# Attention scores and maxima as couples of 64-row products on the two halves of the array

## The diff under test

The high and low parts of the queries are kept with one 512-column chunk of two on partitions 0 to 63 and the other on 64 to 127; keys stand on both halves. Every product of scores and maxima is over 64 rows, and comes in couples, one on each half of the array, into two banks. The scores of a step are four couples (ones x negated maxima, high x high, low x high, high x low) in place of four products; the maxima of a head are 32 couples in place of 64 products. The maxima use the high parts alone. A couple takes two places of the ring at once. The low parts of the keys reach the other half by a DMA. VectorE sums three tiles of 16 (before: four), GpSimd 13.

```diff
-SUM_DVE = (2, 5, 8, 12)
+SUM_DVE = (3, 7, 11)
...
-        qhh = [sb(f"qhh{s}", [P, N], F32R, at=att) for s in range(2)]
-        qlm = [sb(f"qlm{s}", [DH + 1, N], F32R, at=att) for s in range(2)]
-        klh = [sb(f"klh{s}", [P, N], F32R, at=att) for s in range(2)]
-        kh1 = [sb(f"kh1{s}", [DH + 1, N], F32R, at=att) for s in range(2)]
+        qh = [sb(f"qh{s}", [P, N // 2], F32R, at=att) for s in range(2)]
+        ql = [sb(f"ql{s}", [P, N // 2], F32R, at=att) for s in range(2)]
+        kh = [sb(f"kh{s}", [P, N], F32R, at=att) for s in range(2)]
+        kl = [sb(f"kl{s}", [P, N], F32R, at=att) for s in range(2)]
+        nm = [sb(f"nm{s}", [P, N // 2], F32R, at=att) for s in range(2)]
+        one = sb("one", [P, P], F32R, at=att)
...
-                tiles = [("max", j) for j in range(done, upto)]
+                couples = [("max", k) for k in range(done, upto)]
+                head = couples[:-1][:1]
+                middle = couples[1:-1]
+                tail = couples[-1:]
                 if g in outs:
-                    tiles += [("out", 2 * (g - 1)), ("out", 2 * (g - 1) + 1)]
+                    tail += [("out", 2 * (g - 1)), ("out", 2 * (g - 1) + 1)]
                 if g in turns:
-                    tiles.append(("turn_h", g - TURN_GROUP))
-
-                n = len(tiles)
-                cut0 = (n + 1) // 3
-                cut1 = cut0 + n // 3
+                    tail.append(("turn_h", g - TURN_GROUP))
+
                 if g + 1 < GROUPS:
-                    order += tiles[:cut0] + [("scores", 2 * g + 2)] + tiles[cut0:cut1] + [("scores", 2 * g + 3)] + tiles[cut1:]
+                    order += head + [("scores", 2 * g + 2)] + middle + [("scores", 2 * g + 3)] + tail
...
             def store_max(s):
-                sp.dma_start(qlm[s][DH:DH + 1, :].bitcast(F32).rearrange("o (t p) -> o t p", p=P),
-                             nmx[:].bitcast(F32)).then_inc(mrow, 16)
+                for e in range(2):
+                    sp.dma_start(nm[s][e * DH:e * DH + 1, :].bitcast(F32).rearrange("o (t p) -> o t p", p=P),
+                                 nmx[e * (KT // 2):(e + 1) * (KT // 2), :].bitcast(F32)).then_inc(mrow, 16)
+
+            def double_low(G, s):
+
+                sp.wait_ge(pj_dve, G * QK_ITEMS + QK_ITEMS)
+                for e in range(2):
+                    to, src = (kl[s][half(o), :].bitcast(F32).rearrange("p (c e n) -> p c e n", e=2, n=T)[:, :, e, :] for o in (e, 1 - e))
+                    sp.dma_start(to, src).then_inc(kl_in[s], 16)
...
                 for i in range(QK_ITEMS):
-                    cols = slice(i * T, (i + 1) * T)
+                    e, cols = i % 2, slice(i * T, (i + 1) * T)
+                    q, k = half(e), half(1 - e)
                     ps = psum[:, bank + i, :]
                     act.wait_ge(pj_full, G * QK_ITEMS + i + 1)
-                    act.activation(qhh[s][0:DH, cols], ps[0:DH], ACT.Identity, bias=bqk_h[s][0:DH, 0:1])
-                    act.activation(klh[s][DH:P, cols], ps[DH:P], ACT.Identity, bias=bqk_h[s][DH:P, 0:1]).then_inc(pj_hi, 1)
+                    act.activation(qh[s][q, couple_columns(i)], ps[q], ACT.Identity, bias=bqk_h[s][q, e:e + 1])
+                    act.activation(kh[s][k, cols], ps[k], ACT.Identity, bias=bqk_h[s][k, e:e + 1]).then_inc(pj_hi, 1)
                     act.wait_ge(pj_hi, G * QK_ITEMS + i + 1)
-                    act.activation(qhh[s][DH:P, cols], qhh[s][0:DH, cols], ACT.Copy).then_inc(pj_dup, 1)
+                    act.activation(kh[s][q, cols], kh[s][k, cols], ACT.Copy).then_inc(pj_dup, 1)
...
             def proj_qk(G, s, i, bank=S_BANK):
-                cols = slice(i * T, (i + 1) * T)
+                e, cols, pair_cols = i % 2, slice(i * T, (i + 1) * T), couple_columns(i)
+                q, k = half(e), half(1 - e)
                 ps = psum[:, bank + i, :]
                 dve.wait_ge(pj_hi, G * QK_ITEMS + i + 1)
-                dve.tensor_copy(kh1[s][0:DH, cols], klh[s][DH:P, cols])
-                dve.scalar_tensor_tensor(qlm[s][0:DH, cols], ps[0:DH], bqk_h[s][0:DH, 0:1], qhh[s][0:DH, cols], ALU.add, ALU.subtract)
-                dve.scalar_tensor_tensor(klh[s][0:DH, cols], ps[DH:P], bqk_h[s][DH:P, 0:1], klh[s][DH:P, cols], ALU.add, ALU.subtract).then_inc(pj_dve, 1)
+                dve.scalar_tensor_tensor(ql[s][q, pair_cols], ps[q], bqk_h[s][q, e:e + 1], qh[s][q, pair_cols], ALU.add, ALU.subtract)
+                dve.scalar_tensor_tensor(kl[s][k, cols], ps[k], bqk_h[s][k, e:e + 1], kh[s][k, cols], ALU.add, ALU.subtract).then_inc(pj_dve, 1)
...
-            def max_tile(rb, i, j):
-                ps = ring_wait(rb, i)
-                dve.tensor_reduce(mx4[:, j // CHUNKS, j % CHUNKS:j % CHUNKS + 1], ps, AX_X, ALU.max).then_inc(ring_free, 1)
+            def max_couple(rb, r, k):
+                qt, c = divmod(k, CHUNKS)
+                for e in range(2):
+                    ps = ring_wait(rb, r + e)
+                    dve.tensor_reduce(mx4[:, e, qt, c:c + 1], ps, AX_X, ALU.max).then_inc(ring_free, 1)
...
-            def max_tile(rb, r, s, j):
-
-                qt, c = divmod(j, CHUNKS)
-                ps = ring_slot(rb, r)
-                pe.matmul(ps, qhh[s][:, qt * P:(qt + 1) * P], klh[s][:, c * T:(c + 1) * T],
-                          start=True, stop=True).then_inc(ring_full, 1)
+            def couple_product(banks, s, k):
+
+                qt, c = divmod(k, CHUNKS)
+                for e in range(2):
+                    mm = pe.matmul(banks[e], qh[s][half(e), qt * P:(qt + 1) * P], kh[s][half(e), c * T:(c + 1) * T], start=True, stop=True)
+                return mm
+
+            def max_couple(rb, r, s, k):
+
+                couple_product([ring_slot(rb, r + e) for e in range(2)], s, k).then_inc(ring_full, 2)
...
                 keys = slice(kt * P, (kt + 1) * P)
-                for j in range(2):
-                    cols = slice((2 * cp + j) * T, (2 * cp + j + 1) * T)
-                    ps = psum[:, S_BANK + 2 * (t % 2) + j, :]
-                    pe.matmul(ps, klh[s][:, keys], qhh[s][:, cols], start=True, stop=False)
-                    mm = pe.matmul(ps, kh1[s][:, keys], qlm[s][:, cols], start=False, stop=True)
+                cols = slice(cp * T, (cp + 1) * T)
+                parts = ((one[:], nm[s]), (kh[s][:, keys], qh[s]), (kl[s][:, keys], qh[s]), (kh[s][:, keys], ql[s]))
+                for n, (left, right) in enumerate(parts):
+                    for e in range(2):
+                        mm = pe.matmul(psum[:, S_BANK + 2 * (t % 2) + e, :], left[half(e)], right[half(e), cols],
+                                       start=(n == 0), stop=(n == len(parts) - 1))
                 mm.then_inc(s_full, 1)
```

More of the change, by code:

```diff
@@ L156, in adaln_block @@
         hT = sb("hT", [P, HALVES, N], at=att)
-        qhh = [sb(f"qhh{s}", [P, N], F32R, at=att) for s in range(2)]
-        qlm = [sb(f"qlm{s}", [DH + 1, N], F32R, at=att) for s in range(2)]
-        klh = [sb(f"klh{s}", [P, N], F32R, at=att) for s in range(2)]
-        kh1 = [sb(f"kh1{s}", [DH + 1, N], F32R, at=att) for s in range(2)]
+        qh = [sb(f"qh{s}", [P, N // 2], F32R, at=att) for s in range(2)]
[4 more added lines that the diff above has]
+        one = sb("one", [P, P], F32R, at=att)
         vv = sb("vv", [P, KT, P], at=att)
-        wqk_h = [sb(f"wqk{s}", [P, HALVES, P], at=att) for s in range(2)]
+        wqk_h = [sb(f"wqk{s}", [P, HALVES, 3 * DH], at=att) for s in range(2)]
         wv_p = sb("wv_p", [P, HALVES, P], at=att)
-        bqk_h = [sb(f"bqk{s}", [P, 1], at=att) for s in range(2)]
+        bqk_h = [sb(f"bqk{s}", [P, 2], at=att) for s in range(2)]
         wo_p = sb("wo_p", [P, D], at=att)
@@ L170, in adaln_block @@
         oT = sb("oT", [P, N], at=att)
-        mx4 = sb("mx4", [P, KT, CHUNKS], at=att)
+        mx4 = sb("mx4", [P, 2, KT // 2, CHUNKS], at=att)
         mx1 = sb("mx1", [P, KT], at=att)
@@ L265, in adaln_block @@
         pj_full, pj_hi, pj_dup, pj_dve = sem("pj_full"), sem("pj_hi"), sem("pj_dup"), sem("pj_dve")
+        kl_in = [sem(f"kl_in{s}") for s in range(2)]
         ring_full, ring_free = sem("ring_full"), sem("ring_free")
@@ L309, in max_places @@
                 weight[g] = 3
-            return [-(-RING_MAX * sum(weight[:g + 1]) // sum(weight)) for g in range(GROUPS)]
+            return [-(-COUPLES * sum(weight[:g + 1]) // sum(weight)) for g in range(GROUPS)]
         FIRST, MIDDLE, BRIDGE, LAST = 0, 1, 2, 3
@@ L355, in places @@
                 return 2 if j == TWINS - 1 else 1
-            return int(kind in ("max", "sum", "out", "proj_v"))
+            if kind == "max":
+                return 2
+            return int(kind in ("sum", "out", "proj_v"))
         def pair_plan(which):
@@ L376, in place, with half, couple_columns @@
             return [r for k, _, r in PLAN[which][hh] if k == kind][-1]
+        def half(e):
+            return slice(e * DH, (e + 1) * DH)
+        def couple_columns(i):
+            return slice(i // 2 * T, (i // 2 + 1) * T)
```

(59 more changed lines are left out.)

## The program it belongs to

```python
h = NUM_HEADS                                    # 16, ATTN_DIM 64
q = _split_heads(x @ Wq + bq, h)
k = _split_heads(x @ Wk + bk, h)
v = _split_heads(x @ Wv + bv, h)
scale = 1.0 / jnp.sqrt(jnp.float32(ATTN_DIM))
pattern = jnp.einsum('bhid,bhjd->bhij', k, q) * scale
prob = jax.nn.softmax(pattern, axis=-2)
out = jnp.einsum('bhis,bhid->bhsd', prob, v)
```

## The kernel as it stood

| | |
|---|---|
| time, median of 3 | 4837.88 us (4835.5 to 4839.3) |
| the profiled execution's time | 4833.63 us |
| its span | 4831.8 us |
| TensorE busy, of the span | 4504.0 us (93%) |
| VectorE busy | 3447.5 us (71%) |
| GpSimd busy | 2736.8 us (57%) |
| ScalarE busy | 2191.5 us (45%) |
| granted TensorE clock, mean | 0.977 |

### Profiler output for the unedited kernel

The page is one execution under the profiler, slowest core; times in us unless marked ns, Lnnn a source line. Parts: engine busy times, 40 slices in busy tenths (PEclk is TensorE's granted clock), DMA queues, the critical chain, the costliest instruction groups (busy, mean ns, idle before and its releaser), DMA issues.

```text
span 4831.8 us, 57873 instructions
## 1 busy us (share of the span) xinstructions
PE 4504.0 (93%) x21400; PEld 2750.5 (57%) x21400; DVE 3447.5 (71%) x4562; ACT 2191.5 (45%) x3523; POOL 2736.8 (57%) x1202
## 2 busy tenths in 40 slices
PE   7999999999999999999999999858999896989898
PEld 5555555555555555555555555426777665767575
DVE  6888878878788788787888887465655454566455
ACT  5434444434444444444444444315565443555442
POOL 3666656566555565565565666705666233666432
PEclk9999999999999999999999999979999998999999
DMA  2000000000000000000000000010000100000001
GB/s 65 1 5 4 2 5 1 5 5 1 5 4 2 5 1 5 5 1 5 4 2 5 3 2 2 1 57 1 0 1 1 36 1 18 1 1 1 1 1 35
DMA packets 58327, 36.26 MB, mean 8 GB/s; under 512 B 33684, under 2 KB 56168, under 8 KB 58088
## 3 DMA queue, kind: packets, MB, share of 16 engines
q1 hardware_dynamic: 58088, 33.02, 2.4%
HBM read 28.54 MB, written 4.19 MB: 7 GB/s over the span
## 4 chain that ended last, share of the span: by engine, by line
POOL 48%; issue 26%; PE 11%; DVE 8%; ACT 4%; POOLq 1%; DMA 0%; DVEq 0%; SPq 0%; ACTq 0%
POOL accp L738 36%; POOL lp L760 4%; PE psum L1627 3%; POOL accp L734 3%; PE psum L1756 2%; POOL rnorm L750 2%; POOL qk_u L755 2%; PE psum L1769 2%; DVE ssq L1227 1%; ACT lp L941 1%; PE psum L1673 1%; ACT qk_sq L925 1%; DVE qk_w L1239 1%; POOL ug_l L788 1%; DVE lneg L1253 1%
## 5 line engine op out<-in xcount | busy, mean ns | idle before, releaser
L738 POOL TENSOR_TENSOR accp<-accp,prob 128x1024 f32<-128x1024 f32 x640 | 1593.7, 2490 | 712.1 <-ACT prob L895 675.1
L895 ACT ACTIVATE prob<-psum 128x1024 f32<-128x1024 f32 x1024 | 1041.4, 1025 | 1559.6 <-PE psum L1478 1400.0
L1124 DVE TENSOR_REDUCE mx<-psum 128x1 f32<-128x512 f32 x1984 | 1276.3, 684 | 383.9 <-PE psum L1449 338.5
L1489 PE MATMUL psum<-prob,vv 128*64 128x512 f32 x4096 | 991.6, 605 | 0.0
L1477 PE MATMUL psum<-qhh,klh 128*128 128x512 f32 x2048 | 826.1, 403 | 14.0 <-DVE klh L1087 11.8
L1478 PE MATMUL psum<-qlm,kh 65*128 65x512 f32 x2048 | 814.0, 397 | 0.0
L1449 PE MATMUL psum<-klh,qhh 128*128 128x512 f32 x1984 | 710.1, 419 | 30.5 <-DVE mx L1124 27.2
L1449 PEld LDWEIGHTS psum<-klh,qhh 128*128 128x128 f32 x1984 | 346.3, 189 | 430.6 <-DVE mx L1124 272.2
L1489 PEld LDWEIGHTS psum<-prob,vv 128*64 128x64 f32 x4096 | 248.4, 136 | 511.3 <-issue 433.6
L1477 PEld LDWEIGHTS psum<-qhh,klh 128*128 128x128 f32 x2048 | 390.4, 191 | 178.3 <-issue 69.7
L1147 DVE TENSOR_TENSOR accd<-accd,prob 128x1024 f32<-128x1024 f32 x192 | 421.6, 2196 | 22.5 <-ACT prob L895 21.3
(11 more groups left out here) (194 smaller groups left out, 6451.4 us busy)
## 6 DMA issues: line engine op xcount, KB each, us to landing
rot_l<-const_rot SPq DMA_DIRECT2D x2, 2048.0 KB, 8.7
out<-lpT SPq DMA_DIRECT2D x32, 128.0 KB, 1.7
wqkv_l<-L_ffn_wqkv SPq DMA_DIRECT2D x4, 768.0 KB, 9.7
w_l<-L_ffn_w SPq DMA_DIRECT2D x4, 618.0 KB
wqk<-L_attn_Wq SPq DMA_DIRECT2D x32, 64.0 KB, 2.0
wqk<-L_attn_Wk SPq DMA_DIRECT2D x32, 64.0 KB, 2.0
wv_p<-L_attn_Wv SPq DMA_DIRECT2D x16, 128.0 KB, 2.2
wo_p<-L_attn_Wo SPq DMA_DIRECT2D x16, 128.0 KB, 2.0
```

Of the source, the lines that this page charges most:

```text
L738: pool.tensor_tensor(acc_p[cp][:], first[:], prob[kt % PRING][:], ALU.add).then_inc(pool_sum, 1)
L895: act.activation(prob[t % PRING][:], psum[:, S_BANK + 2 * (t % 2):S_BANK + 2 * (t % 2) + 2, :].rearrange("p a b -> p (a b)"), ACT.Exp, sca ...
L1124: dve.tensor_reduce(mx4[:, j // CHUNKS, j % CHUNKS:j % CHUNKS + 1], ps, AX_X, ALU.max).then_inc(ring_free, 1)
L1489: mm = pe.matmul(psum[j * DH:(j + 1) * DH, O_BANK, :], vv[:, kt, s * DH:(s + 1) * DH], prob[t % PRING][:, j * T:(j + 1) * T], start=(kt == ...
```

## On the chip

Faster: a run takes 2.4% less time than it did.

The changed kernel took 4723.2 us (median of four runs, 4718.1 to 4724.3) against 4836.7 us in the same series: ratio 0.9763, 95% interval 0.9746 to 0.9780, so 113.5 us faster. Its profiled execution has a span of 4721.0 us.

What follows compares the result with a forecast made beforehand. The prediction took TensorE to bound the attention stage; from 4838 us it took 118 for couples and 15 for head starts, added 30 for new waiting, and forecast 4735 us, range 4630 to 4870.

Steps and rivals of the forecast that it cites:

- The gains (couples and head starts): Attention stage: score and maxima products made as couples save 118 us, a cast gone from each projection saves 15.
- the new waiting: Attention stage: couples needing two of three ring banks free wait for VectorE's reductions and adds, 1 us a head, +30.
- -3.9 us a head: Attention stage: scores cost 2.8 us a head more, maxima 6.7 less; taken as -118 us over 32 heads.
- TensorE bounds the stage: Attention stage: TensorE is busy 2593.8 of 2700 us, VectorE 2146.1, GpSimd 1614.7.
- A couple costs 0.255 us: Score and maxima products: two 64-row products overlap, but not for nothing, against 0.233 us if the overlap were perfect.
- The price of 0.265 us for two: Later stage: eight 64-row products on alternating halves, 0.133 us each, read as an imperfect overlap.
- Two adds fewer on VectorE: Attention sums: two adds of 2.2 us a head go, without counted gain, since VectorE isn't the bound on average.
- GpSimd's two more adds: Attention sums: the two adds more a head on GpSimd fit into its idle time, at no counted cost.
- The start of each head: Head starts: a VectorE cast goes from each of a head's four projections, 0.5 us a head, -15 in all.

## Afterwards

### Why the prediction was right or wrong

The main cause of the measured 113 us is that two 64-row products on the two halves of the array take the time of one, so that the 64 maxima products of a head take 32 slots in place of 64. With VectorE's reductions cut to 64 of 512 columns in both kernels, the change took 4613.5 us and the kernel before 4819.4: 206 us, with the moved sums in it. With both products of each maxima couple on one half, the change took 4923.5 us, 200 more. Of the 206, some 92 are given back, since VectorE hands the banks back too late: its full reductions cost the changed kernel 110 us and the kernel before 18. How much is given back depends on where VectorE's adds stand: the couples with the old sums brought only 48 us.

The forecast, 4735 us with a range of 4630 to 4870, held the 4723 us, but by luck its total came so close. The gains (couples and head starts), put at 133 us together, measured 206, and the new waiting, put at 30, measured 92: errors of 73 and 62 us against each other. A slip stands in the sum as well: -3.9 us a head over 32 heads is -126 and not -118, which would have made the forecast 4727 us.

- *TensorE bounds the stage, and maxima in half the slots are the gain*: right. The tests with short reductions and with one half of the array show it.
- *A couple costs 0.255 us, so -118 us*: mis-sized. Score couples start 0.23 us apart, as single 128-row products do, and so do maxima couples whose banks are free. The term measured up to 206 us (the starts of the heads and the moved sums are in that figure), near the 231 us of 992 slots of 0.233 us. The price of 0.265 us for two was the mean over a whole stretch of eight 64-row products of the later stage, and that mean hid a complete overlap. The single records of the kernel before start two and two, 7 ns apart; from one two to the next it is 0.320, 0.216 and 0.216 us, and 0.313 from the last to what follows (medians of 128 such stretches, which differ by a few ns). In the middle of the stretch two thus take 0.216 us, what the prediction had worked out for one alone (0.22). The rest is a dear start and a dear end of the stretch.
- *New waiting for banks, 1 us a head, +30 us*: right mechanism, mis-sized threefold. It is 92 us. The step that failed was to weigh VectorE by its share of the stage (2146 of 2700 us busy) and call it no bound on average. Intervals of three couples took 5.05 us where short reductions gave 4.61; those of two couples took 4.36 with full reductions and 4.37 with short ones. The longest stand behind the sums' reciprocals, which keep VectorE for 3.36 us each: 6.19 us in place of 5.26 with short reductions.
- *Two adds fewer on VectorE lie off the path*: wrong. With the couples and the old tiles (2, 5, 8, 12) the kernel took 4789.4 us, so 66 of the 113 us hang on the sums. And most of it is where the adds stand: three tiles at 4, 8, 12, all ahead of three couples in the second head of a pair, took 4769.8 us. An add ahead of three couples stretched that interval from 5.05 to about 6.07 us, one ahead of two couples by at most 0.02. The sums changed alone, without couples, made the kernel 18 us slower (4854.3 us), so the two parts don't add up: -48 and +18 alone, -113 together.
- *GpSimd's two more adds fit its idle time*: only in part. They made the sums' reciprocals wait, 87.8 us in place of 28.7 without couples and 79.7 in place of 29.5 with them. Without couples that stretched the interval behind them from 5.09 to 6.04 us in the first heads of the pairs; with couples it went from 6.07 to 6.19.
- *The start of each head is shorter by 0.5 us, -15*: mostly missed. TensorE's wait for VectorE's low parts before a head's first scores fell from 11.8 to 4.4 us in all, so 7 us.
- Not seen at all: a couple's two waits. TensorE's queue has an extra instruction for the first of them; with one wait for both banks the change took 4687.4 us, 36 less. It shortened the intervals of three couples from 5.05 to 4.88 us and left those of two at 4.36, so it counts behind late banks and is probably a part of the 92 us and not beside them; the two weren't tested together.
- Not seen either: the first scores start 9 us later, at 104.6 us after the span's start in place of 95.2. From 62 to 104 us the first maxima run at a granted clock of 0.62 of full speed, so most of it on the lower of TensorE's two levels, where the kernel before has 0.97 from 60 to 96 us:

```profile
62.00:104.00 42.00, 36.52 (x143) 22.36 (x141) 28.70 (x28) 24.36 (x75) 10.21 (x20) 0.62 0.00 0
60.00:96.00 36.00, 29.72 (x173) 22.22 (x172) 31.93 (x34) 27.00 (x87) 13.36 (x24) 0.97 0.02 5
```

The columns are the stretch, its length, busy us and instructions of PE, PEld, DVE, ACT and POOL, then the clock, the DMA share and GB/s; the first line is of the change. Ahead of the fall at 65 us TensorE made a maxima couple and eight one-column products in turn, and VectorE waited for it before each reduction. The size of this loss differs between executions: in five other kernels with the couples, whose work up to there is the same, the first scores started at 99.8 to 104.9 us.

The Trainium skill, "TensorEngine Tiling (Array Packing)", section "PSUM Bottleneck", says that tiling speeds up TensorE but not the emptying of PSUM, which may become the bottleneck after a fourfold speedup. The traces agree, and here two halves were enough: 1984 reductions of 684 ns stand in both kernels, and the wait for them grew from 272 to 442 us.

### What to carry to other kernels

When products are packed on the array's halves, count a couple as one slot, and then ask whether the engine that empties PSUM can hand back two banks per slot: look at it interval by interval, not by its share of the stage. Other work of that engine belongs where few couples follow; moving three adds by one tile each was worth 47 us here. Read the price of a packed product from the distances inside a stretch: a mean over a short one holds its start and its end too. Take two banks with one wait on the later count when the semaphore counts in order.

### What the runs showed of the hardware that was not expected

- The overlap of 64-row products of the type fp32r was complete: 0.23 us for a couple, with two weight loads of 0.185 us each beside one stream.
- A product that starts together with its own weight load, after the values or after a late bank, pushes the next one to 0.33 us in place of 0.23: in the change's trace a maxima couple behind values starts at 1150.11, the scores behind it at 1150.45. So a late bank costs its wait and about 0.1 us behind it.
- A full 128-row product behind a 64-row couple starts later than behind another 128-row one. In the kernel before, from scores to an output product, the median was 234 ns over 59 cases. In the change, from a maxima couple to an output product, it was 500 ns over 60 cases, as at 1041.91 and 1042.41, but most of that is a late bank: with short reductions the median was 327 ns, so about 0.09 us is left.

```profile
1041.91 0.49 PE L1485 MATMUL psum<-kh,qh 64*128 64x512 f32 x2 [0.67 <-DVE mx L1159]
1042.41 1.98 PE L1549 MATMUL psum<-oT,wo_p 128*128 128x512 f32 x4
```

The same 0.09 us stands in the kernel before between a 128x128 product and one of 128x64: from maxima to values the median was 326 ns (352 cases), from maxima to scores 232. The Trainium skill, "TensorEngine Tiling (Array Packing)", section "Key Properties", says that changing the tiling mode drains the engine; these distances agree with that, though no run isolated it.
